# Transposing tile 1 of the attention probabilities before or after the next pair's projection

### What does this kernel compute?

```python
latent_kv = x @ w_kv_down
kv = latent_kv @ w_kv_up
k, v = (kv[..., :HD], kv[..., HD:])
q = (x @ w_q).reshape(Bx, Tx, N_HEAD, HEAD_SIZE)
att = jnp.einsum('bqhd,bkhd->bhqk', q, k) * scale
att = jnp.where(causal, att, -jnp.inf)
att = jax.nn.softmax(att, axis=-1)
y = jnp.einsum('bhqk,bkhd->bqhd', att, v)
return y @ w_out
...
x = x + _L0_attn_ref(_layernorm(x, axis=-1), ...)
x = x + _L0_ffn_ref(_layernorm(x, axis=-1), ...)
```

### What was edited?

In `step` of TensorE the transposes of tile 1 come directly behind the values, and the projection of the next pair behind them. Nothing else differs: the same instructions with the same waits, and the other engines' lists are as they were.

```diff
                 values(n - 1, (k - 1) % NP, cur)
+                if cur:
+                    transposes(n, 1)
                 if nxt:
                     project(n + 1, (k + 1) % NP, m + (k + 1) // NP)
-                if cur:
-                    transposes(n, 1)
                 if post is not None:
```

### What did one profiled run look like?

One profiled execution on the slowest core, in us unless ns is written; L12 is line 12 of the kernel. 1 busy time (PEld: TensorE's weight loads), 2 busy tenths in 40 slices (PEclk: granted clock), 3 DMA queues, 4 the chain that ended last, 5 costly groups with the idle time before them and its releaser, 6 DMA issues. The chain is left out here.

```text
span 891.6 us, 20258 instructions
## 1 busy us (share of the span) xinstructions
PE 861.8 (97%) x6565; PEld 679.7 (76%) x6565; DVE 629.1 (71%) x2355; ACT 623.2 (70%) x1618; POOL 591.4 (66%) x597
## 2 busy tenths in 40 slices
PE   7999999999999999999999999999998989999995
PEld 3677777777777777777777777777776989988884
DVE  5677687877787778778778787788888565554442
ACT  4677777777777777777777778766786757655552
POOL 4376566578557946765786569566648688656676
PEclk9999999999999999999999999999999989999997
DMA  6496430010000000000000010000001334333333
GB/s 191 165 348 253 195 108 2 1 31 7 2 11 28 1 1 10 28 2 1 28 11 1 7 31 1 2 10 27 14 14 43 43 52 68 42 47 51 48 50 29
DMA packets 43750, 44.70 MB, mean 50 GB/s; under 512 B 4080, under 2 KB 35696, under 8 KB 43648
## 3 DMA queue, kind: packets, MB, share of 16 engines
q0 software_dynamic: 16528, 26.03, 12.1%
q1 hardware_dynamic: 27120, 17.38, 7.1%
HBM read 15.28 MB, written 28.12 MB: 49 GB/s over the span
## 5 line engine op out<-in xcount | busy, mean ns | idle before, releaser
L395 POOL TENSOR_TENSOR prob<-prob,row_inv 128x512 f32<-128x512 f32 (+3 forms) x256 | 319.5, 1266 | 218.8 <-DVE row_inv L758 218.7
L544 ACT ACTIVATE prob<-prob,neg_max 128x256 f32<-128x256 f32 (+3 forms) x512 | 280.7, 550 | 13.5 <-DVE neg_max L751 3.6
L1214 PE MATMUL low_ps<-PT,v_sb 128*64 128x512 f32 (+3 forms) x1024 | 152.0, 439 | 0.3 <-ACT PT L550 0.3
L1214 PEld LDWEIGHTS low_ps<-PT,v_sb 128*64 128x64 f32 x1024 | 68.1, 136 | 92.3 <-issue 65.9
L763 DVE COPY PT<-low_ps 128x512 f32<-128x512 f32 (+1 forms) x128 | 104.7, 818 | 35.5 <-PE low_ps L1201 33.8
L555 ACT ACTIVATE v_sb<-mid_ps 128x512 f32<-128x512 f32 x64 | 38.2, 597 | 105.5 <-PE mid_ps L1143 105.4
L1059 DVE TENSOR_TENSOR prob<-mid_ps,prob 128x512 f32<-128x512 f32 x71 | 49.1, 691 | 79.4 <-PE mid_ps L1143 42.8
L751 DVE CUSTOM_DVE_ANT_0 prob<-mid_ps,mask 128x128 f32<-128x128 f32 (+1 forms) x256 | 93.5, 421 | 15.9 <-PE top_ps L1187 7.9
L544 ACT ACTIVATION_READ_ACCUMULATOR prob<-prob,neg_max 128x1 f32 x512 | 95.7, 187 | 0.0
L1201 PE MATMUL low_ps<-ident,prob 128*128 128x128 f32 x640 | 91.9, 274 | 3.2 <-DVE PT L763 2.7
L550 ACT ACTIVATE PT<-top_ps 128x1024 f32<-128x1024 f32 x64 | 65.7, 1027 | 39.1 <-PE top_ps L1201 39.1
(11 more groups left out here) (229 smaller groups left out, 1883.3 us busy)
## 6 DMA issues: line engine op xcount, KB each, us to landing
routed_rows<-W_dn POOLq DMA_DIRECT2D x8, 2080.0 KB
X<-routed_rows SPq DMA_DIRECT2D x37, 65.0 KB
X<-routed_rows SPq DMA_DIRECT2D x17, 130.0 KB
X<-in_L_attn_x SPq DMA_DIRECT2D x8, 256.0 KB, 5.6
W_ffn<-in_L_ffn_Wg SPq DMA_DIRECT2D x8, 256.0 KB, 4.9
W_ffn<-in_L_ffn_Wu SPq DMA_DIRECT2D x8, 256.0 KB, 5.1
W_dn<-in_L_ffn_Wd SPq DMA_DIRECT2D x8, 256.0 KB, 4.2
out<-X SPq DMA_DIRECT2D x8, 256.0 KB, 2.3
```

The source lines that it names most:

```text
L395: nc.gpsimd.tensor_tensor(p_pair(i), p_pair(i), row_inv[:, i, :].unsqueeze(2).to_broadcast([P, 2, P * (i + 1)]), ALU.mult).then_inc(S["nor ...
L544: nc.scalar.activation(p_at(i, h), p_at(i, h), ACT.Exp, bias=neg_max[:, i, h:h + 1], scale=-1.0, accum_out=row_sum[:, i, h:h + 1]).then_in ...
L1214: last = nc.tensor.matmul(y_ps[h * HD:(h + 1) * HD, j * P:T], v_sb[:, half, j, o + h * HD:o + (h + 1) * HD], PT[:, h, j, j:NT, :].rearrang ...
```

### How long did it take before?

| what | before |
|---|---|
| median of 3 runs | 891.94 us (890.4 to 893.39) |
| the profiled execution | 894.1 us, span 891.6 us |
| granted TensorE clock, mean | 0.989 |
| TensorE matmuls busy | 861.8 us (97% of the span) |
| TensorE weight loads busy | 679.7 us (76%) |
| VectorE busy | 629.1 us (71%) |
| ScalarE busy | 623.2 us (70%) |
| GpSimd busy | 591.4 us (66%) |

### Faster or slower?

The kernel needs nearly the same time, 0.41% less.

| what | before | after |
|---|---|---|
| median of 20 runs each, beside each other | 891.34 us (889.42 to 895.46) | 888.25 us (885.03 to 891.48) |
| ratio of after to before, 95% interval | | 0.9959 (0.9949 to 0.997) |
| the profiled execution | 894.1 us, span 891.6 us | 887.36 us, span 884.9 us |
| TensorE matmuls busy | 861.8 us | 854.7 us |
| TensorE weight loads busy | 679.7 us | 673.8 us |

The two traces differ by 6.7 us, twice the 3.1 us between the medians, so the pair of traces overstates the change.

The account below looks back on a forecast made before the run. TensorE, busy 97% of the span, was taken as the bound. Late steps cost 3.5 us over seven sequences, against perhaps 1 us of waits for the tile 1 copy: +2.5 us, about 894.5 us, between 889.5 and 900.5.

Parts of the forecast that it names:

- TensorE isn't waiting for that copy in usual steps: At the projection: VectorE's copy of tile 1, idle 0.66 us, would start earlier, but nothing comes off the end.
- 1 us in all for waits of tile 2: Transposes of tile 2 waiting for VectorE's copy of tile 1: perhaps 1 us in all, set against the loss.
- a term that the forecast put at nothing: TensorE's new order: it removes no work, only moves about 0.6 us of transposes, so can only make or fill holes.
- the late norms near the scatters: Steps around the scatters: GpSimd's norm ends at 433.32 and 443.23, while TensorE is free at 432.41 and 442.94.
- holes of 0.9 and 0.3 us: TensorE waits before tile 1's transposes in the two late steps, some 0.1 us more with the signal.
- 0.5 us net in each of seven sequences: Loss in late steps: 0.2 us for the first, 0.3 for the second; 3.5 us over seven sequences.
- the forecast's net price: First late step: 0.2 us lost net, as part of the hole replaces the output projection's wait for copied values.
- the forecast 0.3 us: Second late step of a sequence: 0.3 us lost net from the late norm.
- No stall in usual steps: Transposes of tile 1 in a usual step find their input ready 0.11 us before wanted: no stall, no slack.
- The other side: VectorE's earlier copy and subtraction carry into the next step, maxima and norms 0.4 us sooner in late steps: 889 us.

Follow-up runs that it names:

- the third trace: The changed kernel unaltered, run a third time beside the old kernel on one chip: 892.36 us against 894.17, ratio 0.9986.

### Why was the prediction wrong?

The forecast was 894.5 us, slower by 0.3%; measured were 888.25 us against 891.34, a ratio of 0.9959 (0.9949 to 0.997); two later sets of runs of the same two kernels gave 1.0001 (0.9983 to 1.0019) and 0.9986 (0.9969 to 1.0002).

**The main cause of the gain that every trace repeats is the early copy of tile 1 on VectorE.** The forecast said that TensorE isn't waiting for that copy in usual steps, so that nothing comes off the end. That step failed. In a usual step TensorE's transposes of tile 2 started 0.12 us after the copy ended, 1.11 us behind the start of the output projection's weight loads; with the copy 0.71 us earlier in the step they start 0.88 us behind it, and the step fell from 9.95 to 9.78 us. The forecast had taken its rows from a seventh step of a sequence, in which the load for tile 2 came 0.18 us behind the copy while other loads still ran; there the statement holds, and that step fell from 10.08 to 10.01 us only. The forecast let one step stand for all.

Of the steps of sequences 2 to 7, 33 don't stand behind row scatters of GpSimd. They fell from 337.9 to 335.3 us. Nine of them are usual steps, in which the load for tile 2 had come 0.12 us behind the copy. They gained 1.5 us, and with the changed order kept and the copy alone held back to its old place in the step they were back at 89.7 us, against 89.6 before and 88.0 with the copy free. This is what shows the cause. Eighteen more, in which tile 2 hadn't waited for the copy, gained 1.1 us and kept 0.9 of it with the copy held back: TensorE's order gained there by itself, a term that the forecast put at nothing and whose reason stays open. The whole kernel with the copy held back took 900.69 us against 894.58 for the old one, most of it lost near the scatters. The forecast did allow 1 us in all for waits of tile 2 for the copy; the nine steps alone gave 1.5.

**The largest part of the first trace's gain, at the scatters, did not repeat.** Of the 6.7 us between the first two traces 2.6 are the steps above and 3.4 are steps behind scatters. The forecast took the late norms near the scatters as fixed, with holes of 0.9 and 0.3 us, 0.5 us net in each of seven sequences (the late steps are in six, the third to the eighth), 3.5 us in all. The holes are real, but what makes the norm late by that much is GpSimd's third scatter in a step: VectorE's maxima of tile 0 then start about 1 us late, which is called held here. Take the first and second steps of sequences 3 to 7, ten in all, each behind three scatters. With two of the eight scatters of each sequence left out none of them was held in either order, and the ten took 99.4 us in both. A held step costs 0.7 to 0.8 us in either order: (103.4 - 99.4) / 5 in the old one, (105.8 - 99.4) / 9 in the changed one. So it is the number of holds that moves. The old order had five of ten in each of three traces, one in each sequence. The changed order had one in the first trace, and the ten steps took 100.0 us instead of 103.4; in two later traces it had seven and nine, and they took 104.6 and 105.8. In these two a held first step was always followed by a held second one, which the old order never showed.

Where the first step was held in both orders, the forecast's net price was near: 10.68 us against 10.54, 0.14 us more where 0.2 was forecast, since the output projection waited for the copied values until 7.0 us into the step in either order. The second step cost more than the forecast 0.3 us, 10.6 us against 10.13, because it was now held itself. Over the five sequences the third trace lies 0.5 us a sequence above the old order, as forecast, the second 0.2 above, the first 0.7 below. That the third agrees is in part luck, as it comes from a hold that the forecast didn't have.

By its traces the changed order thus lies between 3.4 us under and 2.4 us over the old one in these steps, which is as large as its sure gain. That this is why the ratio was 0.996 in one set and 1.000 and 0.999 in others is argued from one trace of each set, not shown; whether the chip plays a part isn't shown either. Against the gain also stand 1.2 to 1.4 us that the changed kernel lost in its first 16 us in each of three traces, which the forecast did not have.

**No stall in usual steps** was right: TensorE comes to the transposes 4.41 us into the step, just where it came to the projection before (4.42), and the norm ends 0.11 us ahead of that. In the first sequence there is one stall of 0.8 us, where GpSimd also normalizes the next sequence's input; the first sequence as a whole took 0.2 us longer.

**The other side** named in the forecast, 889 us, had the right end but the wrong road: VectorE's early work was to bring the next step's maxima forward by 0.4 us in the late steps. In the late step of the first trace the maxima came earlier because they weren't held, and in the next two traces they were held more often than in the old order.

What stays open: what decides whether a maximum is held. In one pair of traces the scatter began 1.65 and 1.64 us into the step with a hold in the first and none in the second.

### What carries over to other kernels?

When an engine looks full, compare the end of the producer with the start of the consumer, step after step: a constant distance of about a signal's time (0.12 us here) may be a wait, even where the row marks no idle time. Holding the producer back in a run of its own tells, for the same distance also stood between the norm and the transposes, where nothing waited. Do this in every kind of step: one step out of many can be the exception. Moving a producer ahead of independent work pays as far as its consumer waits behind, here 0.17 us in nine of 33 steps, and not by the 0.66 us that the copy had stood idle. And where a pair of traces differs by twice the medians, take a second trace of each kernel before giving the difference a cause.

### What had not been expected of the hardware

VectorE's maxima of tile 0, which start at 1.63 us of a step without scatters, started at 1.8 to 2.1 us in most steps behind scatters and at 2.3 to 3.0 us in the held ones, near the end of the third scatter (431.40 against 430.42 + 0.96 = 431.38 in one trace). The maxima of tile 1, the same operation on another tile, started in that step at 429.53, while the second scatter ran from 429.14 to 430.11, and weren't held. The Trainium skill, SBUF — State Buffer, section "SBUF: two separate sides", says that VectorE and GpSimd share one pair of ports as an exclusive lock, which the first to start keeps for its whole instruction; of VectorE's operations it names those in a 2-port mode and those with two inputs from SBUF. The maxima take one input from PSUM and only the mask from SBUF, so they aren't of the second kind, and no run here shows whether they are of the first. The held maxima start as a lock would have it; the maxima of tile 1 don't, nor do the unheld ones of tile 0, which started 1.9 us into a step, inside the third scatter. So that the lock is the cause isn't shown.

The four traces of the changed order without the held copy reached the first score matmul at 15.5 to 15.8 us, the six others at 14.3, though TensorE's program is the same up to there. Two rows of the start, before:

```profile
6.14 1.10 PE L1137 MATMUL top_ps<-W_ffn,wdT 128*128 128x512 f32 x2 [1.14 <-DMA W_ffn<-in_L_attn_w_kv_up]
7.08 1.46 PE L1125 MATMUL out_ps<-idle_bf 128*128 128x512 bf16 x6
```

and after:

```profile
5.80 2.05 PE L1137 MATMUL top_ps<-W_ffn,wdT 128*128 128x512 f32 x2 [0.79 <-DMA W_ffn<-in_L_attn_w_kv_up]
7.64 2.62 PE L1125 MATMUL out_ps<-idle_bf 128*128 128x512 bf16 x6
```

The same matmuls took nearly twice as long, with the granted clock given as 1.00 (full, 2.4 GHz) from 5.5 to 10 us in both traces. The first score came 1.2 us later, more than a third of the measured gain, and this wasn't explained.
